# A second block table: 32 feed-forward blocks run beside the routing of the last tokens

## The chip, the cores and the metric

The kernel runs on one core of a Trainium2 chip. The metric is device time of one execution in microseconds (us), smaller is better. The engines are TensorE (PE in the rows; its weight loads are PEld), VectorE (DVE), ScalarE (ACT), GpSimd (POOL) and SyncE (SP); the last two also issue the DMAs, SP the plain ones, POOL the indirect ones. TensorE runs at one of two clocks, 1.2 or 2.4 GHz, shown as a granted clock of 0.50 or 1.00.

## What is computed

One transformer layer over 128 sequences of 64 tokens (8192 tokens, width 128): a normalised cross attention with 16 heads, then a feed-forward network in which each token is sent to one of 8 experts.

```python
x = x + xattn(_layernorm(x), ctx, ctx, Wq, bq, Wk, bk, Wv, bv, Wo, bo)
...
logits = xf @ Wr.T + br                     # xf = layernorm(x), 8 logits per token
expert_idx = jnp.argmax(logits, axis=-1)
h = relu(einsum('td,efd->etf', xf, W1) + b1[:, None, :])    # 128 -> 512
y = einsum('etf,edf->etd', h, W2) + b2[:, None, :]          # 512 -> 128
out = y[expert_idx, arange]
x = x + out
```

## The kernel before

**Stages.** Stage 1 projects q, k and v and ends near 71 us. Stage 2 does the attention, 64 tiles of 128 tokens (two sequences each), as a software pipeline written out by hand: `STEPS` = 83 steps n = 0 to 82, and in each step every engine does its part of several tiles of different age (`stage2` on TensorE and VectorE, `softmax` on ScalarE, `masks` on GpSimd). Tile m enters at step m; its output projection is added to X (L654, `x1_done`) at step m + 9. Steps 64 to 82 are the drain: no tile enters any more.

**Routing.** Eight tiles make a routing batch j = 0 to 7. For batch j the pipeline does, at step 8j + M: the seed of the inverse root on VectorE (M = 18), twelve small Newton steps on GpSimd (`newton`, M = 19 and 20), the logits' scaling and first maximum on VectorE (L586 to L593, M = 21), the one-hot choice (L598 to L604, M = 22), its running counts on TensorE (L851, L853, M = 22), the destination of every token (L612 to L619, `dest_done`, M = 23), and on GpSimd the conversion of these to integers (L418) and eight indirect DMAs that scatter the batch's rows into the DRAM tensor `rows`, sorted by expert (L425, two per step, M = 23 to 26). So batch 5 is scattered in steps 63 to 66, batch 6 in 71 to 74, batch 7 in 79 to 82. GpSimd is in order: the Newton steps of batch 7 (steps 75, 76) stand behind the scatters of batch 6.

**Table and feed-forward.** When all batches are counted, VectorE turns the counts into a table (L692 to L726, a chain of small operations on one partition, each waiting for the one before): for each of `NB` = 71 blocks of 128 rows where it starts and which expert it has. SP writes 8 blocks of padding rows behind the experts' ends (L336, L337), waits for the table and for every scatter, and loads the blocks (`load_block`, L350) into a ring `RT` of `RR` = 8; the load of block b waits until the result of block b − 8 has been written out. Per block: VectorE normalises (L734), TensorE transposes (L904, "T"), ScalarE copies (L505), TensorE does the first matmul of block b − 1 (L918, 8 instructions) and the second of block b − 2 (L931, 8), VectorE adds biases and the residual (L740, L748, L751), ScalarE copies the expert's first-layer weights (L510) and does the ReLU (L514), GpSimd scatters the result to the output (`home`, L435). Each engine's `ffn` is one stage of this pipeline, and VectorE's begins with the normalisation, which waits for the block's load (`rt_in`).

**What sets the order.** Every engine's program is in order, as written; semaphores set the waits. In a stage2 step TensorE first waits for VectorE's step before it (`x1_done`) and, at M = 21, 22 and 23, for the routing's VectorE operations (`scaled`, `hot_done`, `pos_done`).

Of the kernel before, what the change touches and what calls it, by code (L numbers as in the profile page):

```python
# [44 lines left out]
C_ID, C_TRI, C_ONE, C_OWN, C_DEN, C_SEL, C_PREF, C_BASE, C_LIM, C_BLK, C_EPS, C_1H, C_END = np.cumsum(  # L45
    [0, P, P, P, 2 * DK, GT * 64, GT * P, E, E, NT, NB, 1, ST]).tolist()
# [5 lines left out]
def constants():  # L52
# [19 lines left out]
    c[:, C_1H:C_1H + ST] = 1.5  # L72
    pad = np.zeros((P, RW), np.float32)
# [23 lines left out]
STEPS = NT - ST + M_OUT + ST // 2  # L97

# [52 lines left out]
def build(nc, x, ctxT, wts, we, w2, con, pad, ids, out):  # L151
# [6 lines left out]
    with ctx:  # L158
# [34 lines left out]
        BASE = sb("BASE", P, E)  # L193
        POS = sb("POS", P, ST + 1, E)
# [29 lines left out]
        at = 0  # L224
        PADR, at = big(at, RW)
        CMP, at = big(at, NB * E)
        TE, at = big(at, 6, E)
        TB, at = big(at, 4, NB)
        TABI, at = big(at, 2, NB)
        TABI = TABI[0:1].bitcast(i32)  # L230
        WE, at = big(at, E, WEW)
        RT, at = big(at, RR, RW)
# [8 lines left out]
        assert at <= 3 * TOK  # L241
# [36 lines left out]
        cnt_ready, tab_step, tab_ready = sem("cnt_ready"), sem("tab_step"), sem("tab_ready")  # L278
# [9 lines left out]
        def _(sp):  # L288
# [40 lines left out]

            sp.wait_ge(padr_in, 16)  # L330
            for k in range(PADS):
                sp.dma_start(rows[E * CAP + k * P:E * CAP + (k + 1) * P, :], PADR[:]).then_inc(pads_out, 16)

            sp.wait_ge(cnt_ready, 1)
# [7 lines left out]
            def load_block(s):  # L342
                whole = not isinstance(s.n, int)
                if whole or s.n < NB:
                    row = sp.value_load(TABI[0:1, 0, bass.ds(s.n, 1)], min_val=0, max_val=ROWS - P)
                    if isinstance(s.n, int) and s.n == 0:
                        for q in range(4):
                            sp.wait_ge(routed[q], 16 * NT // 4)
                    need(sp, y_out[s.r], 16 * s.it)
                    sp.dma_start(RT[:, s.r, :], rows[bass.ds(row, P), :]).then_inc(rt_in[s.r], 16)  # L350
            steps(sp, 0, NB, RR, load_block, peel=RR)


        @block.gpsimd
        def _(pool):
# [73 lines left out]
            each_step(masks)  # L429


# [6 lines left out]
            steps(pool, 0, NB, RR, home)  # L438
# [5 lines left out]
        def _(act):  # L444
# [50 lines left out]
            each_step(softmax)  # L495

            act.wait_ge(we_in, 16)
            act.wait_ge(tab_ready, 1)
            def ffn(s):
                whole = not isinstance(s.n, int)  # L500
                if whole or 1 <= s.n < NB + 1:
                    b = s.back(1)
                    act.wait_ge(bx_done, b.n + 1)
                    need(act, h_done, b.n - 1)
                    nc.scalar.copy(XT[:, b.r % 2, :], bank(b.r % 2)[:, 0:P]).then_inc(bxt_ready, 1)  # L505
                if whole or s.n < NB:
# [12 lines left out]
        def _(dve):  # L519
# [137 lines left out]
            def stage3_late(s):  # L657
# [12 lines left out]
                if j is not None:  # L670
# [301 lines left out]
```

## Time and profile before

| | |
|---|---|
| time, median of 3 runs | 535.09 us (534.26 to 535.75) |
| the profiled execution | 536.78 us |
| its span, first to last instruction | 534.9 us |
| granted TensorE clock, mean | 0.941 |
| busy: TensorE, its weight loads, VectorE, ScalarE, GpSimd | 87%, 66%, 76%, 58%, 44% of the span |

A busy share is an average over stages with different limits, so it doesn't say what a change in one stage is worth; for that the rows of that stage are read. The profiled execution's own time stands 1.7 us above the median of the three runs; its span is 0.2 us below that median.

### The profile page before, as it was taken

The numbers are of one execution on the slowest core, as the hardware profiler recorded it, in microseconds if no ns is written. First come the engines' busy times: TensorE is split into PE (matmuls) and PEld (weight loads), VectorE is DVE, ScalarE is ACT, GpSimd is POOL, SyncE is SP. The second block draws the span as 40 slices with busy tenths as digits, with TensorE's granted clock in tenths as the row PEclk, the third lists the DMA queues.
The fourth block names the chain that finished last, engine by engine and source line by source line (L and its number), as shares of the span: only waits on it lengthen the run. The fifth ranks groups of instructions, "written<-read, shape, count | busy, mean of one in ns | idle before, by whom it ended". The sixth has DMA issues, their size and how long they took to land.

```text
span 534.9 us, 19185 instructions
## 1 busy us (share of the span) xinstructions
PE 465.3 (87%) x6467; PEld 352.4 (66%) x6468; DVE 408.5 (76%) x1053; ACT 311.0 (58%) x584; POOL 235.2 (44%) x391
## 2 busy tenths in 40 slices
PE   1999968899999999999999999430499999999991
PEld 1666624566666666666666667320399999999991
DVE  5799755787998999999899895426287777777871
ACT  1577755566666666666666665000377777777770
POOL 7233311212226637365472745474245554455452
PEclk9999989999999999999999999655599999999996
DMA  8355211000011112021110106611222222222210
GB/s 260 102 151 148 70 25 18 17 18 19 19 21 40 37 23 55 17 48 35 29 49 18 48 13 219 219 40 46 73 57 74 58 67 64 68 68 65 67 56 0
DMA packets 32480, 33.74 MB, mean 63 GB/s; under 512 B 6419, under 2 KB 25750, under 8 KB 32160
## 3 DMA queue, kind: packets, MB, share of 16 engines
q1 hardware_dynamic: 28096, 24.33, 17.3%
q0 software_dynamic: 4320, 8.53, 4.8%
q8 instruction: 43, 0.70, 0.6%
q14 instruction: 21, 0.17, 0.1%
HBM read 19.10 MB, written 9.99 MB: 54 GB/s over the span
## 4 chain that ended last, share of the span: by engine, by line
PE 71%; issue 10%; DVE 10%; POOL 4%; DMA 2%; ACT 1%; SPq 1%; DVEq 0%; POOLq 0%
PE PS L918 13%; PE PS L931 12%; PE PS L809 10%; PE PS L796 10%; PE PS L879 5%; PE PS L888 4%; PE PS L780 3%; PE PS L785 3%; DVE MX L627 3%; POOL rows L425 3%; PE PS L767 3%; PE PS L833 2%; PE PS L837 2%; PE PS L904 2%; PE PS L844 1%
## 5 line engine op out<-in xcount | busy, mean ns | idle before, releaser
L410 POOL TENSOR_TENSOR VP<-BIG,C 128x128 f32<-128x128 f32 x128 | 56.2, 460 | 130.8 <-PE PS L888 127.0
L435 POOL DMA_INDIRECT out<-SB,BIG x71 | 68.9, 971 | 80.4 <-DVE SB L751 77.2
L627 DVE TENSOR_REDUCE MX<-PS 128x16 f32<-128x1024 f32 x64 | 78.2, 1222 | 29.9 <-PE PS L809 28.4
L796 PEld LDWEIGHTS PS<-C,SB 128*128 128x128 f32 x512 | 54.3, 142 | 67.5 <-ACT SB L494 34.9
L796 PE MATMUL PS<-C,SB 128*128 128x128 f32 x512 | 85.0, 289 | 6.9 <-ACT PT L482 6.6
L510 ACT COPY KM<-BIG 128x644 f32 x71 | 51.7, 729 | 55.4 <-PE PS L918 28.2
L918 PE MATMUL PS<-BIG,KM 128*128 128x128 f32 x568 | 79.7, 283 | 0.4
L494 ACT ACTIVATE SB<-SB 128x1024 f32<-128x1024 f32 x64 | 67.7, 1058 | 21.2 <-DVE SB L635 19.5
L635 DVE TENSOR_TENSOR SB<-PS,MX 128x1024 f32<-128x1024 f32 x64 | 77.4, 1209 | 1.7
L931 PE MATMUL PS<-KM,SB 128*128 x568 | 75.2, 276 | 0.6 <-ACT SB L514 0.6
L918 PEld LDWEIGHTS PS<-BIG,KM 128*128 128x128 f32 x568 | 71.8, 196 | 2.9 <-issue 1.7
L425 POOL DMA_INDIRECT rows<-X,DESTI x64 | 63.8, 996 | 22.3 <-issue 15.7
L809 PE MATMUL PS<-KM,BIG 64*64 64x512 f32 x512 | 70.6, 622 | 2.6 <-DVE SB L635 1.8
L931 PEld LDWEIGHTS PS<-KM,SB 128*128 128x128 f32 x568 | 69.1, 192 | 0.8 <-issue 0.8
L482 ACT COPY PT<-PS 128x512 f32<-128x512 f32 x64 | 37.4, 585 | 37.4 <-PE PS L796 34.9
L491 ACT COPY PT<-PS 128x512 f32<-128x512 f32 x64 | 37.5, 586 | 36.7 <-PE PS L796 36.7
L740 DVE TENSOR_TENSOR SB<-PS,KM 128x512 f32<-128x512 f32 x71 | 49.0, 691 | 11.0 <-PE PS L918 7.1
L514 ACT ACTIVATE SB<-SB 128x512 f32<-128x512 f32 x71 | 44.6, 628 | 6.6 <-DVE SB L740 6.6
L879 PE MATMUL PS<-PT,VP 128*32 128x64 f32 x2048 | 41.9, 222 | 0.0
L888 PE MATMUL PS<-PT,C 128*32 128x128 f32 x1024 | 39.9, 273 | 0.5
L879 PEld LDWEIGHTS PS<-PT,VP 128*32 128x32 f32 x2048 | 31.6, 110 | 10.6 <-issue 10.5
L369 POOL TENSOR_TENSOR X<-X,W 128x512 f32 x16 | 17.4, 1090 | 40.5 <-DVE SB L543 37.3
(108 smaller groups left out, 697.2 us busy)
## 6 DMA issues: line engine op xcount, KB each, us to landing
BIG<-rows SPq DMA_DIRECT2D x71, 66.0 KB
X<-in_x SPq DMA_DIRECT2D x16, 256.0 KB, 3.2
PT<-in_ctxT SPq DMA_DIRECT2D x16, 256.0 KB, 2.8
KM<-BIG SPq DMA_DIRECT2D x256, 16.0 KB
BIG<-in_we SPq DMA_DIRECT2D x1, 2576.0 KB, 11.4
KM<-in_w SPq DMA_DIRECT2D x1, 2048.0 KB
out<-SB,BIG POOLq DMA_INDIRECT x71
rows<-X,DESTI POOLq DMA_INDIRECT x64
```

Of the source, the lines that this page charges most:

```text
L410: last = nc.gpsimd.tensor_tensor(dst, v, own, ALU.mult)
L425: nc.gpsimd.indirect_dma_start(out=rows, out_offset=bass.IndirectOffsetOnAxis(ap=DESTI[:, t:t + 1], axis=0), in_=X[:, j * ST + t, :], in_o ...
L435: nc.gpsimd.indirect_dma_start(out=out, out_offset=bass.IndirectOffsetOnAxis(ap=RT[:, s.r, ID:ID + 1].bitcast(i32), axis=0), in_=YO[:, s.r ...
L494: nc.scalar.activation(SB[:, n % 3, :], SB[:, n % 3, :], ACT.Exp, scale=SCALE).then_inc(exp_done, 1)
L627: nc.vector.tensor_reduce(MX[:, n % 2, :], sc, axis=AX.X, op=ALU.max).then_inc(mx_done, 1)
L635: nc.vector.tensor_tensor(SB[:, n % 3].rearrange("p (h k) -> p h k", h=H), sc, MX[:, n % 2, :].unsqueeze(2).to_broadcast([P, H, SEQ]), ALU ...
L796: last = nc.tensor.transpose(bank(4)[:, i * P:(i + 1) * P], SB[:, n % 3, hp * P:(hp + 1) * P], ident)
L809: last = nc.tensor.matmul(bank(2 * (n % 2) + g)[SEQ * b:SEQ * (b + 1), :], QT[rows_g, n * P + SEQ * b:n * P + SEQ * (b + 1)], KM[rows_g, g ...
L879: nc.tensor.matmul(bank(6)[32 * c:32 * c + 32, at:at + SEQ], VP[:, m % 2, b, 2 * c + z, :], PT[:, m % 2, 2 * c + z, SEQ * b:SEQ * b + SEQ] ...
L888: last = nc.tensor.matmul(bank(5)[32 * c:32 * c + 32, at:at + P], ones[:, t, z, :], PT[:, m % 2, 2 * c + z, :], start=t == 0 and z == 0, s ...
L918: last = nc.tensor.matmul(bank(2 + b.r % 2)[:, c * P:(c + 1) * P], WS[:, b.r % 4, c * P:(c + 1) * P], XT[:, b.r % 2, :], start=True, stop= ...
L931: last = nc.tensor.matmul(bank(4 + b.r % 2)[:, 0:D], HT[:, b.r % 2, c * P:(c + 1) * P], w, start=c == 0, stop=c == FC - 1)
```

## The change

A first table is made from the counts of batches 0 to 4 alone (`J1` = 4): of each expert the blocks that are already full. Forty tiles make at least `NB1` = (40·128 − 8·127) / 128 = 32 full blocks, and the first table holds 32 of them. A second table, made when all is counted, holds the other 39. From step `F0` = 67 each step of the drain has one feed-forward stage k = n − 67 beside its own work, on every engine: TensorE does `stage2` and then `ffn`, VectorE and ScalarE `ffn` and then theirs, GpSimd `masks` and then, from step 70, one `home`. The loads of blocks 0 to 23, the paddings, the loads of blocks 24 to 31, and the rest follow one another on SP. The padding row, `WE`, `W2` and the tables have other places in `BIG`, and SP issues their loads during the attention's last steps; the constants grow by 64 columns.

```diff
+F0 = NT + 3
+J1 = 4
+NB1 = (ST * (J1 + 1) * P - E * (P - 1)) // P
...
         @block.sync
-            sp.wait_ge(s_done, NT)
-            sp.dma_start(W2, w2).then_inc(w2_in, 16)
-            sp.wait_ge(vp_done, NT)
             for r in range(2):
                 sp.wait_ge(km_in[r], 16 * H * (NG // 2))
             sp.dma_start(PADR[:], pad).then_inc(padr_in, 16)
             sp.dma_start(WE[:], we).then_inc(we_in, 16)
-
+            sp.wait_ge(s_done, NT - GT)
+            sp.dma_start(W2, w2).then_inc(w2_in, 16)
...
+            sp.wait_ge(tab_ready, 1)
+            sp.wait_ge(s_done, NT)
+            for q in range(4):
+                sp.wait_ge(routed[q], 16 * ST // 4 * (J1 + 1))
+            steps(sp, 0, 3 * RR, RR, load_block(0), peel=RR)
             sp.wait_ge(cnt_ready, 1)
             for e in range(E):
                 end = sp.value_load(CNTI[0:1, e:e + 1], min_val=0, max_val=ROWS - P)
                 sp.dma_start(rows[bass.ds(end, P), :], PADR[:]).then_inc(pads_out, 16)
-            sp.wait_ge(tab_ready, 1)
+            steps(sp, 3 * RR, NB1, RR, load_block(0))
+            sp.wait_ge(tab_ready, 2)
             sp.wait_ge(pads_out, 16 * (PADS + E))
...
+            steps(sp, NB1, NB, RR, load_block(1), peel=NB1 + RR)
...
         @block.gpsimd
-            each_step(masks)
...
-            steps(pool, 0, NB, RR, home)
+            for n in range(STEPS):
+                masks(Step(n // ST, n % ST, ST))
+                if n >= F0 + 3:
+                    k = n - F0 - 3
+                    home(Step(k // RR, k % RR, RR))
+            steps(pool, STEPS - F0 - 3, NB, RR, home)
...
         @block.vector
+                    if j == J1:
+                        nc.vector.tensor_copy(BASE1[:], POS[0:1, ST, :]).then_inc(early, 1)
...
+            def table(n):
+                if n == NT:
+                    for r in range(2):
+                        dve.wait_ge(km_in[r], 16 * H * (NG // 2))
+                    dve.wait_ge(early, 1)
+                    blocks_of(FULL, BASE1[:], 0.0)
+                    running_sum(UPTO, FULL)
+                if n == NT + 1:
+                    passed(NB1, UPTO)
...
+                if n == NT + 2:
+                    starts(NB1, GAIN)
+                    nc.vector.tensor_tensor(TABI[:, 0, 0, 0:NB1], TB[0:1, 1, 0:NB1], C[0:1, C_LIM:C_LIM + NB1], ALU.add).then_inc(tab_ready, 1)
...
+                if n == NT - ST + M_POS:
+                    dve.wait_ge(base_carry, NS + 1)
+                    nc.vector.tensor_copy(CNTI[:], BASE[0:1, :]).then_inc(cnt_ready, 1)
+                    blocks_of(ALL, BASE[0:1, :], float(P - 1))
...
+            for n in range(F0):
+                stage2(Step(n // ST, n % ST, ST))
+                table(n)
+            dve.wait_ge(pt_done, 2 * NT)
+            dve.wait_ge(vp_done, NT)
+            for n in range(F0, STEPS):
+                k = n - F0
+                ffn(Step(k // RR, k % RR, RR))
+                stage2(Step(n // ST, n % ST, ST))
+                table(n)
+            steps(dve, STEPS - F0, NB + 3, RR, ffn, tail=3)
...
         @block.tensor
+            for n in range(F0, STEPS):
+                k = n - F0
+                stage2(Step(n // ST, n % ST, ST))
+                if k == 2:
+                    pe.wait_ge(rd_done, NG)
+                ffn(0)(Step(k // RR, k % RR, RR))
+            steps(pe, STEPS - F0, NB1, RR, ffn(0))
```

On GpSimd, the end of the program's routing part before: the last inverse root (to X), the conversion and the eight scatters of batch 7, and after them the homes.

```order
L390 TENSOR_TENSOR X<-YY,Y 128x8
L418 CAST DESTI<-DEST 128x8
L425 DMA rows<-X,DESTI 67456x132 x8
L136 UNCONDITIONAL_BRANCH
L136 ISA
L435 DMA out<-SB,BIG 8192x128
```

The same place now (L450 is a home, L443 a scatter).

```order
L408 TENSOR_TENSOR X<-YY,Y 128x8
L450 DMA out<-SB,BIG 8192x128 x3
L436 CAST DESTI<-DEST 128x8
L443 DMA rows<-X,DESTI 67456x132 x2
L450 DMA out<-SB,BIG 8192x128
L443 DMA rows<-X,DESTI 67456x132 x2
L450 DMA out<-SB,BIG 8192x128
L443 DMA rows<-X,DESTI 67456x132 x2
L450 DMA out<-SB,BIG 8192x128
L443 DMA rows<-X,DESTI 67456x132 x2
L450 DMA out<-SB,BIG 8192x128 x4
```

Three homes stand ahead of the conversion (those of blocks 6 to 8) and three among the eight scatters, then that of block 12 and the rest; batch 6, ahead of this, has four homes among its scatters and behind them, and one between the halves of the next inverse root.

On VectorE, the end of step 69 and the beginning of step 70 before: the attention's last operations on a tile (L651, L654, L664), then the one-hot choice of batch 6 (L598 to L604).

```order
L651 TENSOR_TENSOR OT<-PS,NUM 128x128
L654 TENSOR_TENSOR X<-PS,X 128x128
L664 BN_STATS STAT<-X 128x6
L598 TENSOR_TENSOR LG<-PREF,C 128x64
L600 TENSOR_REDUCE TOP<-LG 128x8
L604 TENSOR_TENSOR HOT<-LG,TOP 128x64
```

The same place now (L683 to L696 are the attention's, L765 and L766 a piece of the second table, L793 normalises a block, L799 adds the first bias, L807 and L810 the second bias and the residual, L628 to L634 are the choice).

```order
L683 TENSOR_TENSOR OT<-PS,NUM 128x128
L686 TENSOR_TENSOR X<-PS,X 128x128
L696 BN_STATS STAT<-X 128x6
L765 TENSOR_TENSOR BIG<-BIG 1x8
L766 TENSOR_SCALAR BIG<-BIG 1x8
L793 TENSOR_SCALAR BIG<-BIG 128x128
L799 TENSOR_TENSOR SB<-PS,KM 128x512
L807 TENSOR_TENSOR SB<-PS,KM 128x128
L810 TENSOR_TENSOR SB<-SB,BIG 128x128
L628 TENSOR_TENSOR LG<-PREF,C 128x64
L630 TENSOR_REDUCE TOP<-LG 128x8
L634 TENSOR_TENSOR HOT<-LG,TOP 128x64
```

Ahead of each of the three routing parts now stands a feed-forward stage: a normalisation that waits for a load, a bias that waits for TensorE's first matmul of two blocks before, and a residual that waits for TensorE's second matmul of three blocks before.

On SP, where the loads of blocks 8 to 23 (a loop) end and the paddings begin (L350 loads a block, L362 writes a padding, L361 reads where).

```order
L350 DMA BIG<-rows 128x132
L140 REGISTER_ALU
L140 COMPARE_AND_BRANCH
L361 TENSOR_LOAD CNTI
L361 ISA x2
L362 ISA
L362 DMA rows<-BIG 128x132
```

Before, the eight paddings stood ahead of the first load of a block; now they stand between the loads of blocks 23 and 24.

## Rows read from the trace of the kernel before

**Rows 1.** Busy time by stretch of the drain; the clock is the column behind POOL.

```profile
340.00:360.00 20.00, 8.58 (x41) 7.19 (x41) 6.43 (x33) 1.12 (x3) 9.86 (x18) 0.50 0.23 66
360.00:381.00 21.00, 0.47 (x9) 0.42 (x9) 9.19 (x31) 0.73 (x1) 10.10 (x19) 0.50 0.18 56
```

**Rows 2.** Chain of waits that ended last, around the start of the feed-forward.

```profile
358.30 0.98 POOL rows L425
...
376.78 2.30 DMA rows<-X,DESTI
380.44 1.95 DMA BIG<-rows
```

**Rows 3.** Timeline, GpSimd's routing of batches 6 and 7 (start, duration, what).

```profile
341.46 0.21 POOL L390 TENSOR_TENSOR X<-YY,Y 128x8 f32<-128x8 f32 x1
...
349.23 1.02 POOL L425 DMA_INDIRECT rows<-X,DESTI  x1 [0.93 <-POOL DESTI L418]
...
358.30 0.98 POOL L425 DMA_INDIRECT rows<-X,DESTI  x1 [0.31 <-issue]
...
362.38 0.21 POOL L390 TENSOR_TENSOR X<-YY,Y 128x8 f32<-128x8 f32 x1
```

**Rows 4.** Timeline, VectorE in the drain: seed, choice, destination, table.

```profile
334.94 0.17 DVE L680 TENSOR_SCALAR HALF<-VAR 128x8 f32<-128x8 f32 x1
...
341.81 0.22 DVE L586 TENSOR_TENSOR PREF<-PS,X 128x64 f32<-128x64 f32 x1 [3.36 <-POOL X L390]
...
347.74 0.22 DVE L619 TENSOR_REDUCE DEST<-LG 128x8 f32<-128x64 f32 x1
...
364.36 0.23 DVE L604 TENSOR_TENSOR HOT<-LG,TOP 128x64 bf16<-128x64 f32 x1
...
366.10 0.22 DVE L619 TENSOR_REDUCE DEST<-LG 128x8 f32<-128x64 f32 x1
...
366.93 0.68 DVE L705 TENSOR_TENSOR BIG<-BIG,C 1x512 f32<-1x512 f32 x1
```

**Rows 5.** Timeline, TensorE's part of an even step of the drain.

```profile
344.11 0.80 PE L833 MATMUL PS<-RD,C 128*128 128x128 f32 x2 [0.21 <-DVE X L654]
...
345.13 0.86 PE L844 MATMUL PS<-W,X1T 128*128 128x8 f32 x4
```

**Rows 6.** Timeline, SP's paddings and first load, and VectorE's first normalisation.

```profile
367.84 8.94 SPq L337 DMA_DIRECT2D rows<-BIG  x8
...
379.31 0.37 SPq L350 DMA_DIRECT2D BIG<-rows  x1
...
381.14 0.35 DVE L734 TENSOR_SCALAR BIG<-BIG 128x128 f32<-128x128 f32 x1 [6.97 <-DMA BIG<-rows]
```

**Rows 7.** Timeline, TensorE's first blocks (T of block 0, first matmuls) and block 5's.

```profile
381.63 0.45 PE L904 MATMUL PS<-C,BIG 128*128 128x128 f32 x1 [16.42 <-DVE BIG L734]
...
383.09 1.91 PE L918 MATMUL PS<-BIG,KM 128*128 128x128 f32 x8
...
391.32 0.27 PE L904 MATMUL PS<-C,BIG 128*128 128x128 f32 x1
...
391.43 1.06 PE L918 MATMUL PS<-BIG,KM 128*128 128x128 f32 x8
```

**Rows 8.** Windows around the start of the feed-forward, for the clock.

```profile
385.00:386.00 1.00, 1.00 (x7) 1.00 (x6) 0.95 (x2) 0.23 (x1) 0.00 (x0) 0.50 0.21 57
...
387.00:388.00 1.00, 1.00 (x12) 1.00 (x11) 0.79 (x2) 0.65 (x2) 0.00 (x0) 1.00 0.32 72
```

**Rows 9.** Timeline, homes of blocks 0, 5 and 24, and the load of block 8.

```profile
389.17 0.97 POOL L435 DMA_INDIRECT out<-SB,BIG  x1 [11.42 <-DVE SB L751]
...
391.59 0.35 SPq L350 DMA_DIRECT2D BIG<-rows  x1
...
398.64 0.97 POOL L435 DMA_INDIRECT out<-SB,BIG  x1 [0.92 <-DVE SB L751]
...
436.57 0.97 POOL L435 DMA_INDIRECT out<-SB,BIG  x1 [0.85 <-DVE SB L751]
```

**Rows 10.** Page, costliest groups: all homes.

```profile
L435 POOL DMA_INDIRECT out<-SB,BIG x71 | 68.9, 971 | 80.4 <-DVE SB L751 77.2
```

More of the change, by code:

```diff
@@ L193, in build @@
         BASE = sb("BASE", P, E)
+        BASE1 = sb("BASE1", 1, E)
+        DONE = sb("DONE", 1, E + 1)
         POS = sb("POS", P, ST + 1, E)
@@ L337, in _ @@
                 sp.dma_start(rows[bass.ds(end, P), :], PADR[:]).then_inc(pads_out, 16)
-            sp.wait_ge(tab_ready, 1)
+            steps(sp, 3 * RR, NB1, RR, load_block(0))
+            sp.wait_ge(tab_ready, 2)
             sp.wait_ge(pads_out, 16 * (PADS + E))
[L342 to L351, printed above, removed]
+            for q in range(4):
+                sp.wait_ge(routed[q], 16 * NT // 4)
+            steps(sp, NB1, NB, RR, load_block(1), peel=NB1 + RR)
         @block.gpsimd
@@ L934, in _, with ffn, stage, expert @@
-            steps(pe, 0, NB + 2, RR, ffn, peel=RR, tail=2)
+            def ffn(part):
+                def stage(s):
+                    whole = not isinstance(s.n, int)
+                    def expert():
+                        return pe.value_load(TABI[0:1, part, 1, bass.ds(s.back(2).n, 1)], min_val=0, max_val=E - 1)
+                    if whole or s.n < NB:
+                        transpose_rows(s)
+                    if whole or 1 <= s.n < NB + 1:
+                        b = s.back(1)
+                        pe.wait_ge(bxt_ready, b.n + 1)
+                        pe.wait_ge(ws_ready, b.n + 1)
+                        need(pe, hb_done, b.n - 1)
+                        for c in range(FC):
+                            last = nc.tensor.matmul(bank(2 + b.r % 2)[:, c * P:(c + 1) * P], WS[:, b.r % 4, c * P:(c + 1) * P],
+                                                    XT[:, b.r % 2, :], start=True, stop=True)
+                            if c == 1 and (whole or s.n >= 2):
+                                ex = expert()
+                        last.then_inc(h_done, 1)
+                    elif s.n >= 2:
+                        ex = expert()
+                    if whole or s.n >= 2:
+                        b = s.back(2)
+                        pe.wait_ge(h_ready, b.n + 1)
+                        need(pe, yx_done, b.n - 1)
+                        for c in range(FC):
+                            w = W2[:, bass.ds(ex, 1), c, :].rearrange("p a d -> p (a d)")
+                            last = nc.tensor.matmul(bank(4 + b.r % 2)[:, 0:D], HT[:, b.r % 2, c * P:(c + 1) * P], w,
+                                                    start=c == 0, stop=c == FC - 1)
+                        last.then_inc(y_done, 1)
+                return stage
@@ new lines, in _ @@
+            pe.wait_ge(zero_row, 2)
+            for n in range(F0):
+                stage2(Step(n // ST, n % ST, ST))
+            pe.wait_ge(sub_done, NT)
+            pe.wait_ge(pt_ready, 2 * NT)
+            pe.wait_ge(w2_in, 16)
+            pe.wait_ge(tab_ready, 1)
+            for n in range(F0, STEPS):
+                k = n - F0
+                stage2(Step(n // ST, n % ST, ST))
+                if k == 2:
+                    pe.wait_ge(rd_done, NG)
+                ffn(0)(Step(k // RR, k % RR, RR))
@@ L938 @@
+            steps(pe, STEPS - F0, NB1, RR, ffn(0))
+            for k in range(NB1, NB1 + 2):
+                ffn(0)(Step(k // RR, k % RR, RR))
+            pe.wait_ge(tab_ready, 2)
+            steps(pe, NB1 + 2, NB + 2, RR, ffn(1), tail=2)
 def kernel(x, ctx_1024, L0_xattn_Wq, L0_xattn_bq, L0_xattn_Wk, L0_xattn_bk, L0_xattn_Wv, L0_xattn_bv,
```

179 lines of the change are left out of this document (88 added, 91 removed).

## The prediction

> **What bounds the kernel now.** I read the windows of the drain first. From 340 to 381 us TensorE does 9 us of work, VectorE 16, GpSimd 20, and the granted clock is 0.50 [rows 1]: nobody is full, so a chain of waits sets the time. The chain of waits names it: scatters on GpSimd, their landing (2.30 us), the first load of a block (1.95 us) [rows 2]. The timeline gives its links. The inverse root of batch 6 is ready at 341.67 (341.46 + 0.21), its first scatter starts at 349.23, the eighth at 358.30, one each 1.30 us ((358.30 − 349.23) / 7). The Newton steps of batch 7 queue behind them and end at 362.59, 3.3 us after the eighth scatter's end [rows 3]. The choice of batch 7 is a destination at 366.32 [rows 4], eight more scatters follow, and block 0 is normalised at 381.14 [rows 6]. From there TensorE sets the pace: the home of block 5 starts at 398.64, that of block 24 at 436.57 [rows 9], 2.00 us a block. I follow block 24, since it turns out to be the place where the changed kernel is back in that steady state. From its home to the span's end it is 98.3 us (534.9 − 436.57). The sum is made in this execution; its span is 0.2 us below the median of the runs, so a difference is added to 535.09.
>
> **The change, part by part.**
>
> *The early table.* Nine of its twelve operations stand in steps 64 and 65, where VectorE waits for TensorE; without that cover they cost some 2.3 us. The last three follow the seed of step 66, which ends at 335.11 [rows 4]. A 512-element operation took 0.68 us [rows 4]; two of 256 at about 0.4 and one of 32 at about 0.2 end at 336.2. SP needs 1.1 us to read an entry and issue (paddings stand 1.22 us apart, (8.94 − 0.37) / 7), and 1.83 us from issue to the normalisation (379.31 to 381.14) [rows 6]: block 0 is normalised at 339.1 and transposed at 339.6, 42 us earlier than at 381.63 [rows 7]. SP has nothing else to do by then. The earlier loads of `W2` and `WE` delay nobody, since the last K spread stands ahead of them; 64 more constants are 32 KB at the start, 0.1 us. The copy of the counts in step 55 is one operation of eight elements, at most 0.2 us.
>
> *The routing of batch 6 now stands behind feed-forward stages.* Each engine is in order, and the three parts of a choice lie in three successive steps, so each part waits for a stage. At half clock T and the first matmul take 2.2 us and the second 1.9 (eight instructions took 1.91 at 0.50), at full clock 1.3 and 1.0 (1.06) [rows 7, 8]. TensorE's own part of a drain step is 1.9 us at half clock (344.11 to 345.99) [rows 5]. From 339.1: normalisation, reciprocal and attention on VectorE to 340.8; TensorE's step 68 to 342.8, T and first matmul to 345.0; first bias on VectorE 0.7, so the choice begins at 345.8 instead of 341.81 [rows 4]. TensorE, which waits for its first operation, does step 69 from 346.3 to 347.9 and stage 2 to 352.0; residual 0.7, one-hot 0.75: 353.4. Counts 0.6, stage 3 at full clock 2.3, residual 0.7, destination 0.8: 357.9, and 359.7 at half clock. I take 358.2. Bounds: 353.4 with full clock throughout (off 357.9: 1.0 in step 68, 0.9 in stage 1, 0.8 in step 69, 1.8 in stage 2) and 360. Before it was 347.96 [rows 4]: 10 us are given back already, since the inverse root, ready at 341.67, waits for a matmul.
>
> *GpSimd takes twelve transfers a batch, not eight.* First scatter 1.3 us after the destination (347.96 to 349.23) [rows 3, 4]; eight scatters and four homes at 1.30, 15.6; Newton 3.3; the home between its halves 1.3. A home's own time, 971 ns [rows 10], is that of a scatter (980) [rows 3], so I give both the same spacing. Inverse root of batch 7: 358.2 + 21.5 = 379.7, before 362.59. TensorE has finished what it may do (step 76) some 6 us earlier, so I take half clock for what comes next, as it was all through the drain's waits before [rows 1].
>
> *The routing of batch 7.* From 379.7: 0.5 to TensorE's release, stage 10 at half clock 4.1, residual 0.7, one-hot 0.75, counts 0.65, stage 11 4.1, residual and destination 1.5: 392.0, which is 12.3 us, against 3.7 before (362.59 to 366.32) [rows 3, 4]. With full clock in both stages it is 8.7.
>
> *Eight scatters and four homes again*: 392.0 + 1.3 + 15.6 = 408.9, when GpSimd comes to the home of block 13. Meanwhile homes come at one in 3.9 us, and a load waits for the home of eight blocks before, so TensorE goes at that pace through blocks 17 to 20.
>
> *The paddings.* They follow the load of block 23 on SP, and that load needs the home of block 15: 408.9 + 2.6 = 411.5, and 2.4 us more until it can be issued (389.17 to 391.59) [rows 9]: 413.9. Eight paddings and the load of block 24 at 1.22: 424.9. Before, the paddings lay beside the scatters and cost nothing; now VectorE's normalisation of block 24 waits behind them, and the later parts of blocks 22 and 23 queue behind it. Without them block 24 would be loaded some 8 us earlier, of which TensorE, done with stage 23 near 419, would use 7.
>
> *Block 24 onward.* Load to transpose 2.3 (379.31 to 381.63) [rows 6, 7], transpose to home 7.3 in steady state (391.32 to 398.64) [rows 7, 9], and 2.5 for a restart at half clock: in the trace the clock rises between 386 and 387, after some 4 to 5 us at half pace [rows 8]. 424.9 + 12.1 = 437.0, against 436.57. With 0.1 for the constants the sum is +0.5 us. The first 24 blocks start 42 us earlier and end at the old time: batch 7's destination is 25.7 us late (10.2 by batch 6, 6.9 by GpSimd's homes, 8.6 by the stages of steps 77 and 78), and its scatters, the paddings and the restart take the rest. Predicted: 535.09 + 0.5 = **535.6 us**.
>
> *A rule weighed against a row.* GpSimd's transfers now run beside VectorE's normalisations and biases. In the trace they already do in the feed-forward: 71 homes took 971 ns in the mean [rows 10], and a scatter while VectorE waited 980 [rows 3]; nothing is longer. The Trainium skill (SBUF — State Buffer, "SBUF: two separate sides") says that an indirect transfer of GpSimd can't write its descriptors while VectorE runs an instruction that takes both ports of their shared pair, and starts after it. By that rule the transfers would grow; by the rows they don't, and the sum goes by the rows.
>
> **Rivals.**
>
> *A, faster: the stages on the routing's path run at full clock.* The work now added to TensorE could hold the clock up from step 68 on. For it: in steady blocks the clock is 1.00 [rows 8]. Against: it is 0.50 through all of 340 to 381, with TensorE busy 43% of one half [rows 1], and TensorE still waits before steps 69 and 77. Batch 6 at 353.4 (−4.8), batch 7 −3.6: GpSimd reaches block 13 at 400.5, 8.4 earlier: 527.2. It decides from 1.6 us on, when batch 7's destination comes before 390.
>
> *B, slower: half clock through steps 71 to 76.* Then these steps take 5 to 5.7 us instead of 2 to 3, and GpSimd's homes of blocks 4 and 5 wait for their residuals: the inverse root of batch 7 comes 3.4 us later, and batch 6 is at 360 instead of 358.2: +5.2, 540.8. For it: the clock of the drain before. Against: six stages there follow without a wait of the routing, and in such a stretch the clock rose [rows 8].
>
> *C: the change does what it says.* Sixteen stages run beside the routing without lengthening it: 16 · 2.0 = 32 us less, 503. Against: every home is 1.3 us on the engine that ends the chain, and the order on VectorE and TensorE puts a stage ahead of each part of the choice.
>
> *D, slower: GpSimd's transfers lengthen beside VectorE.* If each of the 24 on the chain waited for one normalisation, 0.35 us [rows 6]: 8.4 us, 544.0; decided from 0.1 us each. The homes' mean [rows 10] speaks against it.
>
> **How the numbers follow.** The forecast, parity, has 0.42; A 0.26, B 0.22, C 0.06, D 0.04. A change of 0.3%, 1.6 us, is about what a measurement of this kernel can tell from none. Of the forecast's share 0.29 lie within it, 0.07 below and 0.06 above (its own range, 532 to 539, is that of the two choices' clocks); A gives 0.24 faster and 0.02 the same, B 0.20 slower and 0.02 the same, C is faster, D slower. Faster 0.37, same 0.33, slower 0.30. The range reaches to A's time and to B's, 527 to 541: outside are C, D, and small parts of A and B.
>
> **What would show it.** Block 0's transpose near 339.6; destinations of batches 6 and 7 (the operation on VectorE behind L642) near 358 and 392; the first of the homes that stand without scatters between them near 409; a gap of some 11 us on SP between the loads of blocks 23 and 24 with the paddings in it, and TensorE idle for about 7 us there; home of block 24 near 437; granted clock 0.50 from step 77 to 79. If the destinations lie several us earlier, A was right; if TensorE is full at half clock through steps 71 to 76, B; if homes or scatters grow past 1.1 us, D. What would make it wrong: a wait that I placed on the chain and that other work covers, above all the paddings, or an early table that comes later than 336 because the drain's first steps have no slack.

## The result and the profile after

The changed kernel takes 531.0 us (median of 7 runs, 529.22 to 532.63) against 535.75 (7 runs): ratio 0.9905, 95% interval 0.988 to 0.9929. Predicted was 535.6, parity. The profiled execution took 529.22 us, its span is 527.3 us.

The 32 blocks of the title are those of the first table: 16 stages stand in the drain, and 12 blocks were home when the routing's last scatter was issued.

VectorE's timeline of the changed kernel answers to [rows 4, 6]: the seed of step 66, the normalisation of block 0, the first operation of a choice (L616) and the destinations (L651) of batches 6 and 7, the normalisation of block 24.

```profile
331.57 0.17 DVE L712 TENSOR_SCALAR HALF<-VAR 128x8 f32<-128x8 f32 x1
336.05 0.38 DVE L793 TENSOR_SCALAR BIG<-BIG 128x128 f32<-128x128 f32 x1 [3.20 <-DMA BIG<-rows]
342.23 0.21 DVE L616 TENSOR_TENSOR PREF<-PS,X 128x64 f32<-128x64 f32 x1
352.28 0.22 DVE L651 TENSOR_REDUCE DEST<-LG 128x8 f32<-128x64 f32 x1
374.19 0.22 DVE L616 TENSOR_TENSOR PREF<-PS,X 128x64 f32<-128x64 f32 x1 [7.10 <-POOL X L408]
385.16 0.22 DVE L651 TENSOR_REDUCE DEST<-LG 128x8 f32<-128x64 f32 x1
419.86 0.35 DVE L793 TENSOR_SCALAR BIG<-BIG 128x128 f32<-128x128 f32 x1 [6.60 <-DMA BIG<-rows]
```

The seed of step 66 (batch 6's, since 66 = 8·6 + 18; the texts written ahead of the runs call it batch 7's) comes at 331.57, before anything of the change is on a path, and at 334.94 in [rows 4]. So the two spans can't be subtracted as they stand; I count from the seed's end (331.74, 335.11). The profile of the kernel before, taken once more, has it at 332.44; the experiments below, with the same program ahead of it, between 332.2 and 335.8:

```profile
332.44 0.17 DVE L680 TENSOR_SCALAR HALF<-VAR 128x8 f32<-128x8 f32 x1
```

From the seed's end to the span's end the two profiles of before take 199.8 and 199.9 us (534.9 − 335.11, 532.5 − 332.61), the changed kernel 195.6. These 4.2 us agree with the medians' 4.75.

GpSimd's timeline after answers to [rows 3, 9]: last Newton operation of batches 6 and 7, their first scatters, homes of blocks 13, 20, 21 and 24.

```profile
338.11 0.21 POOL L408 TENSOR_TENSOR X<-YY,Y 128x8 f32<-128x8 f32 x1
353.81 0.98 POOL L443 DMA_INDIRECT rows<-X,DESTI  x1 [0.92 <-POOL DESTI L436]
373.85 0.21 POOL L408 TENSOR_TENSOR X<-YY,Y 128x8 f32<-128x8 f32 x1
386.70 0.98 POOL L443 DMA_INDIRECT rows<-X,DESTI  x1 [0.93 <-POOL DESTI L436]
402.34 0.97 POOL L450 DMA_INDIRECT out<-SB,BIG  x1 [0.30 <-issue]
414.08 0.97 POOL L450 DMA_INDIRECT out<-SB,BIG  x1 [0.93 <-DVE SB L810]
422.15 0.97 POOL L450 DMA_INDIRECT out<-SB,BIG  x1 [7.10 <-DVE SB L810]
429.85 0.97 POOL L450 DMA_INDIRECT out<-SB,BIG  x1 [0.93 <-DVE SB L810]
```

Homes 20 and 21 lie 8.1 us apart, where 1.9 is the pace: a hole in the middle of the feed-forward. The chain of waits after goes straight through it: a home lands (block 12), SP issues four loads and eight paddings, the load of block 24 lands.

```profile
401.06 2.58 DMA out<-SB,BIG
403.81 0.35 SPq L350
...
407.38 0.35 SPq L350
...
408.68 0.37 SPq L362
...
418.01 1.83 DMA BIG<-rows
```

TensorE after answers to [rows 7]: it waits for the early table ahead of step 67, 8.2 us for the inverse root of batch 7, then does T, first and second matmul of step 77 at the slow pace, and later waits 5.9 us for block 24. Stage 2's two matmuls (344.32, 345.99) and the last one of step 78 (382.31) are shown for the clock.

```profile
333.17 0.46 PE L903 MATMUL PS<-RD,C 128*128 128x128 f32 x2 [2.41 <-DVE BIG L763]
...
344.32 1.83 PE L979 MATMUL PS<-BIG,KM 128*128 128x128 f32 x8
345.99 1.05 PE L992 MATMUL PS<-KM,SB 128*128 x8
...
374.63 0.45 PE L964 MATMUL PS<-C,BIG 128*128 128x128 f32 x1 [8.18 <-issue]
374.87 1.93 PE L979 MATMUL PS<-BIG,KM 128*128 128x128 f32 x8
376.59 1.91 PE L992 MATMUL PS<-KM,SB 128*128 x8
...
382.31 1.61 PE L992 MATMUL PS<-KM,SB 128*128 x8
...
420.34 0.47 PE L964 MATMUL PS<-C,BIG 128*128 128x128 f32 x1 [5.90 <-DVE BIG L793]
```

Windows after, to be read beside [rows 1, 8]; the clock is the column behind POOL. It is 1.00 again from 346 on, through the second half of stage 2 and stages 3 to 9, falls in the wait for batch 7, and is 0.50 in most of the two stages behind it (the window from 382 to 384 has 0.63).

```profile
336.00:338.00 2.00, 0.79 (x2) 0.49 (x3) 1.95 (x6) 0.61 (x2) 1.45 (x8) 0.50 0.31 68
344.00:346.00 2.00, 2.00 (x12) 2.00 (x11) 1.23 (x6) 1.03 (x3) 0.00 (x0) 0.52 0.00 0
346.00:348.00 2.00, 1.83 (x18) 1.74 (x16) 1.55 (x5) 0.87 (x2) 0.00 (x0) 1.00 0.01 4
...
372.00:374.00 2.00, 0.00 (x0) 0.00 (x0) 0.00 (x0) 0.00 (x0) 1.58 (x7) 0.50 0.08 33
...
413.00:420.00 7.00, 1.44 (x13) 1.25 (x12) 0.40 (x2) 0.99 (x3) 1.12 (x2) 0.83 0.25 73
```

The page after, homes and scatters, answers to [rows 10]:

```profile
L450 POOL DMA_INDIRECT out<-SB,BIG x71 | 69.2, 975 | 79.6 <-DVE SB L810 73.2
...
L443 POOL DMA_INDIRECT rows<-X,DESTI x64 | 63.7, 995 | 22.3 <-issue 15.3
```

### The profile page after: what moved, and what is told of

Same layout as the page of the kernel before. It is cut to its first block, busy times and chain, and to the rows that moved or that the text cites. A ratio compares the mean times of both kernels' runs of the same rounds, so it can differ in the third digit from the quotient of the medians.

```text
span 527.3 us, 19080 instructions
## 1 busy us (share of the span) xinstructions
PE 467.8 (89%) x6467; PEld 354.7 (67%) x6468; DVE 408.1 (77%) x1066; ACT 313.3 (59%) x584; POOL 235.8 (45%) x391
## 4 chain that ended last, share of the span: by engine, by line
PE 70%; DVE 12%; issue 9%; SPq 3%; DMA 2%; ACT 2%; POOL 1%; DVEq 0%; POOLq 0%
PE PS L979 12%; PE PS L992 11%; PE PS L866 10%; PE PS L879 10%; PE PS L949 5%; PE PS L958 4%; DVE MX L659 3%; PE PS L850 3%; PE PS L855 3%; PE PS L837 3%; PE PS L903 2%; PE PS L907 2%; PE PS L964 2%; PE PS L914 2%; PE PS L841 1%
## 5 line engine op out<-in xcount | busy, mean ns | idle before, releaser
L450 POOL DMA_INDIRECT out<-SB,BIG x71 | 69.2, 975 | 79.6 <-DVE SB L810 73.2
L866 PEld LDWEIGHTS PS<-C,SB 128*128 128x128 f32 x512 | 53.6, 140 | 66.6 <-ACT SB L514 35.0
L866 PE MATMUL PS<-C,SB 128*128 128x128 f32 x512 | 83.9, 286 | 7.1 <-ACT PT L502 6.8
L979 PE MATMUL PS<-BIG,KM 128*128 128x128 f32 x568 | 83.7, 290 | 0.6 <-issue 0.2
L514 ACT ACTIVATE SB<-SB 128x1024 f32<-128x1024 f32 x64 | 67.7, 1058 | 20.8 <-DVE SB L667 19.1
L992 PE MATMUL PS<-KM,SB 128*128 x568 | 77.8, 281 | 0.6 <-ACT SB L531 0.6
L979 PEld LDWEIGHTS PS<-BIG,KM 128*128 128x128 f32 x568 | 75.0, 201 | 3.5 <-issue 2.9
L443 POOL DMA_INDIRECT rows<-X,DESTI x64 | 63.7, 995 | 22.3 <-issue 15.3
L992 PEld LDWEIGHTS PS<-KM,SB 128*128 128x128 f32 x568 | 71.5, 198 | 1.1 <-issue 1.0
L879 PE MATMUL PS<-KM,BIG 64*64 64x512 f32 x512 | 69.5, 614 | 2.6 <-DVE SB L667 1.8
L531 ACT ACTIVATE SB<-SB 128x512 f32<-128x512 f32 x71 | 44.6, 628 | 25.0 <-DVE SB L799 24.7
L799 DVE TENSOR_TENSOR SB<-PS,KM 128x512 f32<-128x512 f32 x71 | 49.0, 690 | 13.0 <-PE PS L979 10.0
L949 PEld LDWEIGHTS PS<-PT,VP 128*32 128x32 f32 x2048 | 31.5, 109 | 10.6 <-issue 10.6
L964 PE MATMUL PS<-C,BIG 128*128 128x128 f32 x71 | 20.9, 295 | 19.5 <-DVE BIG L793 10.2
```

Source lines behind the costliest of these rows:

```text
L443: nc.gpsimd.indirect_dma_start(out=rows, out_offset=bass.IndirectOffsetOnAxis(ap=DESTI[:, t:t + 1], axis=0), in_=X[:, j * ST + t, :], in_o ...
L450: nc.gpsimd.indirect_dma_start(out=out, out_offset=bass.IndirectOffsetOnAxis(ap=RT[:, s.r, ID:ID + 1].bitcast(i32), axis=0), in_=YO[:, s.r ...
L514: nc.scalar.activation(SB[:, n % 3, :], SB[:, n % 3, :], ACT.Exp, scale=SCALE).then_inc(exp_done, 1)
L866: last = nc.tensor.transpose(bank(4)[:, i * P:(i + 1) * P], SB[:, n % 3, hp * P:(hp + 1) * P], ident)
L879: last = nc.tensor.matmul(bank(2 * (n % 2) + g)[SEQ * b:SEQ * (b + 1), :], QT[rows_g, n * P + SEQ * b:n * P + SEQ * (b + 1)], KM[rows_g, g ...
L949: nc.tensor.matmul(bank(6)[32 * c:32 * c + 32, at:at + SEQ], VP[:, m % 2, b, 2 * c + z, :], PT[:, m % 2, 2 * c + z, SEQ * b:SEQ * b + SEQ] ...
```

## The experiments

All times in the table but the first column are us behind the end of the seed of step 66 in the run's profiled execution: end of the destinations of batches 6 and 7 (D6, D7) and of batch 7's last Newton operation (root 7), start of the homes of blocks 13 and 24, end of the span.

| run | median, us (runs) | D6 | root 7 | D7 | home 13 | home 24 | end |
|---|---|---|---|---|---|---|---|
| before | 535.75 (7) | 12.8 | 27.5 | 31.2 | 79.3 | 101.5 | 199.8 |
| predicted | 535.6 | 23.1 | 44.6 | 56.9 | 73.8 | 101.9 | 200.2 |
| changed | 531.0 (7) | 20.8 | 42.3 | 53.6 | 70.6 | 98.1 | 195.6 |
| pads_moved | 525.1 (6) | 21.5 | 43.1 | 53.0 | 69.9 | 91.2 | 188.6 |
| routing_first | 531.98 (9) | 19.5 | 42.2 | 50.5 | 68.2 | 97.6 | 195.0 |
| both | 525.22 (6) | 21.3 | 44.8 | 52.6 | 70.1 | 90.2 | 187.7 |
| hold_clock | 533.87 (12) | 21.4 | 43.0 | 55.2 | 72.2 | 100.6 | 198.1 |
| hold_clock30 | 531.34 (6) | 21.4 | 43.0 | 51.3 | 68.2 | 96.9 | 194.4 |
| hold_clock6 | 529.32 (5) | 17.2 | 38.8 | 50.0 | 67.1 | 94.8 | 192.5 |
| pads_clock30 | 521.99 (6) | 20.6 | 42.1 | 50.4 | 67.4 | 88.2 | 185.7 |
| start71 | 528.89 (5) | 13.7 | 31.4 | 42.4 | 65.8 | 94.1 | 192.0 |
| start71_pads | 522.69 (5) | 13.7 | 31.5 | 42.8 | 66.0 | 88.1 | 185.9 |
| start71_pads_clock | 520.75 (5) | 13.7 | 31.4 | 40.9 | 64.7 | 88.8 | 186.5 |
| start75_pads | 527.45 (5) | 13.4 | 28.0 | 39.2 | 69.6 | 91.8 | 189.8 |
| start80_pads | 526.8 (5) | 13.4 | 28.0 | 31.8 | 70.2 | 92.4 | 190.6 |
| start80_pads_first | 523.64 (6) | 13.4 | 28.0 | 31.8 | 66.9 | 89.0 | 187.2 |

The kernel before stood at 535.8 to 537.2 beside them.

**The seed.** Kernel: before, once more.

> The kernel before once more, for its profile. In the profile of the changed kernel the seed of batch 7 in step 66 came at 331.57 us and in that of before at 334.94, ahead of anything that the change adds to the path. If that is run to run (theory), this profile has the seed anywhere between 331 and 335, and the difference of the medians (4.75 us) holds none of it. If the change itself made the attention earlier (rival), it is at 334.9 within 0.3 again, and 3.4 of the 4.75 us come from there.

The first held (332.44). So the 3.4 us between the two first profiles are run to run, and the terms below are counted from the seed.

**The paddings.**

`pad_end(e)` reads an expert's end and issues its padding.

```diff
-            steps(sp, 0, 3 * RR, RR, load_block(0), peel=RR)
-            sp.wait_ge(cnt_ready, 1)
-            for e in range(E):
-                pad_end(e)
+            for b in range(3 * RR):
+                load_block(0)(Step(b // RR, b % RR, RR))
+                if b >= max(RR - 1, STEPS - F0) and ended < E:
+                    ...
+                    for e in range(ended, ended + 2):
+                        pad_end(e)
+                    ended += 2
```

> The eight paddings are issued two behind each of the loads of blocks 16 to 19, where SP waits for homes 3.9 us apart, and no longer between the loads of blocks 23 and 24. Theory (the paddings lie on the path that sets the end): TensorE's 5.9 us without work ahead of block 24 disappear with the restart behind it; homes follow at 2.0 us a block from that of block 20 (414.0), that of block 24 comes at about 422 in place of 429.85, and the time falls by 6 to 8.5 us, to 523 to 525. Rival (other work covers the paddings, the pace of homes and loads sets block 24 anyway): within 1.6 us of the changed kernel's 531.0.

525.1 us, ratio 0.9808 [0.9778, 0.9839]: 5.9 under the changed kernel, and from the seed the end comes 6.9 earlier, with D7 and home 13 within 0.7 of where they were. The hole is gone: where TensorE was busy 1.44 of 7 us (413 to 420, above), it is busy 6.88.

```profile
413.00:420.00 7.00, 6.88 (x59) 6.51 (x58) 5.03 (x14) 5.14 (x10) 3.58 (x4) 1.00 0.21 67
```

Shown: the paddings lay on the path that sets the end. They cost 5.9 us by the medians and 6.9 by the profiles, 0.7 of which stands at home 13 already; the prediction gave 7.

**VectorE's order.**

```diff
                 k = n - F0
-                ffn(Step(k // RR, k % RR, RR))
                 stage2(Step(n // ST, n % ST, ST))
                 table(n)
+                ffn(Step(k // RR, k % RR, RR))
```

> In the drain's steps VectorE does its attention and routing part first and the feed-forward stage behind it; everything else as in the changed kernel. Theory (each part of a choice loses time because it stands behind a stage on VectorE): the destinations of batches 6 and 7 come earlier by 2.6 and, measured from the inverse root, 2.9 us; home of block 13 5.5 us earlier, time about 525.5. Rival (TensorE's own order is what delays the choice, since its counts stand behind the same stage): each destination at most 1 us earlier, time 529 to 531.

531.98 us, no gain. Batch 7's choice is 2.9 us shorter, as the theory had it (8.4 behind the root, 11.3 before), and batch 6's 1.3. How much of this is the order stays open: in this profile the clock also rose sooner (0.75 in the window from 342 and 0.87 in that from 380, where the changed kernel has 0.50), and in pads_moved, with the old order, batch 7's choice took 10.0. And GpSimd converts later: a home stands ahead of the conversion, and its residual now comes behind the destination (which ends at 382.94).

```profile
383.03 0.98 POOL L450 DMA_INDIRECT out<-SB,BIG  x1 [4.11 <-DVE DEST L651]
384.00 0.22 POOL L436 CAST DESTI<-DEST 128x8 int32<-128x8 f32 x1
```

Home 13 gains 2.4, not 5.5, and the end 0.6. Between the two lies a landing: the home that SP waited for took 4.15 us to land, in the changed kernel 2.58 (above).

```profile
400.66 4.15 DMA out<-SB,BIG
```

With the paddings moved as well:

> Stages from step 67, paddings two behind each of the loads of blocks 16 to 19, and VectorE's order with the routing first. In the run with that order alone the destination of batch 7 came 2.2 us earlier from the seed and the home of block 13 2.4, and then a home's landing of 4.15 us and the paddings took it back. Theory (the routing's chain sets the pace until block 17): 1.5 to 2.5 us under the 525.1 of the moved paddings alone, 522.6 to 523.6. Rival (the gain is lost to GpSimd's homes, which then wait for residuals that come later): 524.5 to 526.

525.22 us, as the rival has it: no gain. Root 7 comes 23.5 us behind D6 instead of 21.6. As above a home stands ahead of the conversion, and one home waits 1.1 us for its residual. But in this profile the clock fell again amid the stages, with TensorE busy (the window from 356 below; from 374 and from 386 too), so what the order is worth at a steady clock is not shown.

```profile
356.00:358.00 2.00, 2.00 (x11) 2.00 (x11) 0.40 (x3) 0.73 (x1) 1.21 (x2) 0.50 0.04 8
```

**The clock behind the wait for batch 7.**

```diff
                 if j is not None:
+                    if j == NS - 1:
+                        pe.wait_ge(num_kept, NT)
+                        pe.wait_ge(x1t_ready, 4 * NS)
+                        for _ in range(56):
+                            nc.tensor.matmul(bank(6)[:, 0:P], WO, C[:, C_TRI:C_TRI + P], start=True, stop=True)
                     pe.wait_ge(scaled, j + 1)
```

> Adds 56 multiplications of 128x128 on TensorE whose result nobody reads, between step 76 and its wait for batch 7's scaled logits (8.2 us without work in the changed kernel). Theory (half clock in the two stages on batch 7's path is what the waits still cost): the granted clock is 1.00 from 374 on, the two stages take 2.2 us each in place of 3.9 and 3.6, the destination of batch 7 comes 2.5 to 3 us earlier behind the inverse root (8.4 to 8.8 us in place of 11.3), and the time falls by as much, to about 528.3. Rival (the handovers between the engines set these stages, not the clock): under 1 us, time 530 to 531.

533.87 us, a miss of my own making: the 56 took 12.67 us and outlasted the wait.

```profile
369.35 12.67 PE L899 MATMUL PS<-C,W 128*128 128x128 f32 x112
```

With 30 of them:

> The same as the run with 56 unread multiplications, with 30: one takes 0.226 us (12.67 us for 56), so 30 fill 6.8 of the 8.2 us that TensorE waits, and end before batch 7's logits are scaled. Theory (half clock in the stages of steps 77 and 78 is a term of batch 7's path): granted clock 1.00 from 374 on, stages of 2.1 and 2.3 us, destination of batch 7 8.3 us behind its inverse root in place of 11.3, home of block 13 3 us earlier from the seed of batch 7, time 528 to 529.5. Rival (handovers set these stages): destination 10.5 us or more behind the inverse root, time 530.5 to 531.5.

They end at 377.5, 1.4 us before the stage starts, and the stage runs at full pace (1.31 and 1.06 instead of 1.93 and 1.91):

```profile
370.67 6.86 PE L899 MATMUL PS<-C,W 128*128 128x128 f32 x60
378.95 0.33 PE L969 MATMUL PS<-C,BIG 128*128 128x128 f32 x1 [1.42 <-DVE PREF L616]
379.12 1.31 PE L984 MATMUL PS<-BIG,KM 128*128 128x128 f32 x8
380.26 1.06 PE L997 MATMUL PS<-KM,SB 128*128 x8
```

D7 comes 8.3 us behind the root, which is the theory here; the prediction gave 8.7 for full clock. So the slow clock cost batch 7 3.0 us in the changed kernel's profile. Of these, 2.4 reach home 13 and 1.2 the end; the median, 531.34, shows nothing. It is not always 3.0: in pads_moved, with the same program on TensorE, the clock rose ahead of the second stage, and D7 came 10.0 behind the root. The first matmul of that stage, which took 1.91 us in the changed kernel:

```profile
383.97 1.26 PE L985 MATMUL PS<-BIG,KM 128*128 128x128 f32 x8
```

Where the paddings are out of the way the gain does reach the end:

> Stages from step 67, the paddings moved, and the 30 unread multiplications ahead of the wait for batch 7's scaled logits. Theory (with the paddings off the path, what batch 7's destination gains reaches the end): destination 8.3 us behind the inverse root in place of 10, home of block 24 1.5 to 2.5 us earlier from the seed than with the paddings alone (91.2), end 186 to 187 behind the seed (188.6), time 522.5 to 523.6. Rival (loads and landings of homes take it back, as they took half of it without the moved paddings): end 187.5 to 188.6, time 524 to 525.5.

521.99 us, home 24 and the end 3.0 us earlier than with the paddings alone, 0.9 of it by an earlier D6 of that execution and 1.7 by batch 7's choice (8.3 for 10.0): the theory, with the median 0.5 under its range.

**The clock ahead of batch 6.** 10, 5, 3 and 5 such multiplications in TensorE's waits of steps 67 to 69 (into bank 3).

```diff
+            pe.wait_ge(sub_done, NT)
+            unread(10)
             pe.wait_ge(tab_ready, 1)
             for n in range(F0, STEPS):
                 k = n - F0
+                if k == 1:
+                    unread(3)
                 stage2(Step(n // ST, n % ST, ST))
+                if k == 0:
+                    unread(5)
...
+                    if j == NS - 2:
+                        unread(5)
                     pe.wait_ge(scaled, j + 1)
```

> The changed kernel with 23 unread multiplications of 128x128 in TensorE's waits of steps 67 to 69 (10 before the early table, 5 before the first transpose, 3 before step 68, 5 before batch 6's scaled logits; 0.226 us each at full clock). Theory (the half clock that I assumed for these steps is a real term, and it was only on the path for part of the time): granted clock 1.00 from 334 to 350, batch 6's destination 18.0 to 19.5 us behind the seed in place of 20.8 to 21.5, and the span's end up to 1.5 us nearer to the seed than 195.6. Rival (this stretch is a sum of handovers between engines, and the clock is no part of it): destination 20.5 or more behind the seed.

The clock is 1.00 from 332 to 370, and D6 comes at 17.2 instead of 20.8, earlier than the theory's range; the end comes 3.1 nearer to the seed, where the theory allowed 1.5, time 529.32 (ratio 0.9855 [0.9833, 0.9877]).

```profile
344.00:346.00 2.00, 2.00 (x20) 2.00 (x19) 1.81 (x7) 1.26 (x3) 0.00 (x0) 1.00 0.24 63
```

**Fewer stages beside the routing.** `F0 = NT + 7` begins them in step 71 (12 in the drain).

> Feed-forward stages begin in step 71 instead of 67: 12 stages in the drain, not 16. Theory (the routing's chain sets block 24, each stage and each home ahead of a part of the routing is paid there): batch 6's destination back at 12.9 us behind the seed of batch 7 (20.8 in the changed kernel), the inverse root of batch 7 at 31.5 (42.3), batch 7's destination at 42.8 (53.6), the eighth scatter's neighbours at 60; block 13's home 3 to 5 us earlier in spite of four homes more to come; time 526 to 528.5. Rival (TensorE's work that is not done in the drain has to be done later, 2.0 us a block): four blocks, 8 us slower, 539.

528.89 us (0.9851 [0.9832, 0.9869]), not 539, and 0.4 above the theory's range. D7 is 11.2 us earlier, home 13 4.8, the end 3.6. With the paddings moved:

> Stages from step 71, and the eight paddings two behind each of the loads of blocks 12 to 15. Theory: with the paddings off the path the pace from block 17 on is TensorE's, and it begins earlier by what the routing's chain is shorter: about 4.7 us under the 525.1 of the moved paddings alone, 519 to 522. Rival (four blocks at 2.0 us come back): 533.

522.69 us (0.9723 [0.9702, 0.9743]), 0.7 above the theory's range. With 14 unread multiplications besides:

> Stages from step 71, the paddings moved, and 14 unread multiplications (3.2 us) ahead of the wait for batch 7's scaled logits, where TensorE waits 3.8 us. Theory: stages of steps 77 and 78 at full clock, destination 8.3 us behind the inverse root in place of 11.3, end 183 to 184.5 behind the seed (185.9), time 520 to 521.5 (522.7 without). Rival (what comes earlier there waits for the homes anyway): end 185 to 186, time 522 to 523.5.

520.75 us (0.9706 [0.9679, 0.9733]), the best median, but in its profile the end is 0.6 later than without them and D7 only 9.6 behind the root: that the multiplications help here is not shown. They held the clock through the wait and the first stage, but it fell in the second, whose matmuls took 1.76 and 1.91 us; the second:

```profile
371.81 1.91 PE L1003 MATMUL PS<-KM,SB 128*128 x8
```

Beginning still later, `F0 = NT + 11` and `NT + 16`:

> Stages from step 75, paddings two behind each of the loads of blocks 8 to 11. Theory: batch 6 and the inverse root of batch 7 as before the change (12.9 and 27.5 behind the seed), only batch 7's choice behind stages: destination at 36 to 39, home of block 24 at 87 to 90, end 185 to 188 behind the seed, time 521 to 524. Rival: five stages fewer than from step 71, 10 us more, 532.

> Stages begin only in step 80, behind batch 7's destination, so three instead of 16 run in the drain and none stands ahead of a part of the routing; eight blocks are loaded early, the paddings follow the load of block 7. Theory (what counts is how early batch 7's scatters end and how few homes are still to come then; stages ahead of the routing earn nothing): batch 7's destination 31.2 us behind the seed as before the change, blocks 0 to 7 beside its scatters, first home at 43 to 45, home of block 24 at 87 to 89, span's end 184 to 188 behind the seed (188.6 with stages from step 67 and the same paddings, 185.9 from step 71), time 521 to 524. Rival (blocks computed beside the routing are what the change gains): nine stages fewer than from step 71 at 1.9 us are 17 us more, 203 behind the seed, time 539.

527.45 and 526.8 us: far from the rivals' 532 and 539, but some 3 us above the theory. In the latter only the first two paddings follow the load of block 7; SP issues a further pair ahead of each of the loads of blocks 9 to 11, which come 3.5 us apart while homes come at 1.28:

```profile
380.06 0.37 SPq L350 DMA_DIRECT2D BIG<-rows  x1
381.19 1.56 SPq L359 DMA_DIRECT2D rows<-BIG  x2
383.51 0.49 SPq L350 DMA_DIRECT2D BIG<-rows  x1
...
386.97 0.37 SPq L350 DMA_DIRECT2D BIG<-rows  x1
```

In the former pairs of paddings stand between the loads too, and those of blocks 9 to 12 come 3.3 to 4.7 us apart; what that costs there was not tested. With stages from step 80 and all eight paddings behind the load of block 7:

> Stages from step 80, and all eight paddings between the loads of blocks 7 and 8, where SP has 12 us to wait for the first home. Theory (in the run with stages from step 80 the pairs of paddings spread the loads of blocks 8 to 11 to 3.4 us apart and cost what was missing): loads of blocks 8 to 11 follow at 1.2 to 1.4 us, home of block 24 at 87 to 89 behind the seed (92.4), end at 185 to 187 (190.6), time 521.5 to 523.5 (526.8). Rival (TensorE's later start is what costs there): end 189.5 to 191 behind the seed, time 526 to 528.

523.64 us, the end 187.2 behind the seed: the theory to within 0.2. The paddings lie beside the scatters, and the first home starts after their end.

```profile
368.24 8.18 SPq L362 DMA_DIRECT2D rows<-BIG  x8
...
379.03 0.97 POOL L450 DMA_INDIRECT out<-SB,BIG  x1 [0.30 <-issue]
```

So a kernel that does three stages in the drain instead of 16, and none ahead of a part of the routing, is faster than the changed kernel, 523.6 against 531.0. Most of this is the place of the paddings (16 stages with the paddings moved: 525.1). What it keeps of the change is that the first blocks no longer wait for the routing's last scatters: its first home starts 43.4 us behind the seed, before it was 54.1 (389.17 − 335.11).

## Why the prediction was wrong

Its chain was nearly right link by link; three of its sizes were not. In stretches, predicted and measured: seed to D6 23.1 and 20.8; D6 to root 7 21.5 and 21.6; to D7 12.3 and 11.3; to home 13 16.9 and 17.0; to the load of block 24 16.0 and 15.7; to its home 12.1 and 11.8; to the end 98.3 and 97.5. Sum of the differences −4.5, the whole miss (4.6) but for rounding.

- **The step that failed: "The routing of batch 6 now stands behind feed-forward stages", taken at 358.2 (23.1 behind the seed; measured 20.8).** Half of the miss, in two terms. The larger is the links themselves, TensorE's parts and the handovers, each 0.1 to 0.5 us too long. In pads_moved the clock went as the sum has it, half through stage 2 and full in stage 3, and D6 came at 21.5, where the sum's 357.9 is 22.8; at full clock throughout the sum gave 18.3 (353.4 − 335.11), the run with the clock held 17.2. So 1.1 to 1.3 us were counted too long at either clock. The smaller is the clock: the prediction took 0.3 above its 357.9 for stage 3, and in the changed kernel's profile the clock rose already between stage 2's two matmuls (0.52 in the window before 346, 1.00 behind it), which makes the other 0.7. It does not rise at the same place each time: with the same program up to there, D6 came at 20.6 and 20.8 and, with the rise behind stage 2, at 21.4 to 21.5. The clock's price over this stretch, 4.8 us by the prediction's bounds, is 3.4 to 4.3 by the runs. Pads_moved, the second matmul of stage 2 and the first of stage 3:

```profile
348.80 1.91 PE L998 MATMUL PS<-KM,SB 128*128 x8
...
352.47 1.26 PE L985 MATMUL PS<-BIG,KM 128*128 128x128 f32 x8
```

- **"The routing of batch 7", 12.3**, was 1.0 too long. At full clock it was 0.4 too long (8.3, where the prediction had 8.7), and the clock rose within the second stage's last matmul (1.61 us for 1.91), 0.3 more; the rest is not traced. That it goes at half clock was right for this profile, but not for pads_moved (10.0).
- **From home 24 to the end, 98.3**, was taken over from before as it stood, and was 0.9 too long. All of it lies behind the start of the last home: 7.9 us to the end of the span, before 8.8 (534.9 − 526.10). With stages from steps 71, 75 and 80 it is 8.2, 8.5 and 8.8; the cause stays open. The last homes, before and after:

```profile
526.10 0.97 POOL L435 DMA_INDIRECT out<-SB,BIG  x1 [0.81 <-DVE SB L751]
519.43 0.97 POOL L450 DMA_INDIRECT out<-SB,BIG  x1 [0.81 <-DVE SB L810]
```

- **Rival A** was right on neither batch. Ahead of batch 6 the clock was 0.50 from 336 to 346, and D6 came midway between the forecast and A; batch 7's stages went at 0.50 for the most part. D7 came 3.3 us earlier than forecast (53.6 for 56.9), past the point from which A decides, but mostly for other reasons than A's, and the time ended between the two.
- **GpSimd's twelve transfers a batch, the paddings and the hole of TensorE** (5.9 us; 7 predicted) came as worked out; pads_moved and the late starts show them to be on the path. One size is right by a near tie: the sum reaches the paddings through the home of block 15, the profile's chain through that of block 12 and four loads one behind another.
- **B** is refuted by the clock, 1.00 from 346 to 366. **C**: D7 is 22.4 us later than before. **D**: homes took 975 ns in the mean and scatters 995, before 971 and 996. The prediction's "nothing is longer" is not so: single scatters took up to 1.18 us before, and the longest transfer after took 1.16, but none of these beside the normalisation of a block. By the rule of the Trainium skill (SBUF — State Buffer, "SBUF: two separate sides") a transfer that meets a VectorE instruction with both ports of the shared pair can't write its descriptors until that ends. Twenty transfers of the changed kernel overlap a normalisation, and took 976 ns in the mean and at most 1.02 us: no such wait shows.
- **The early table** came at 332.85, 1.1 behind the seed as worked out (336.2 − 335.11), but not for nothing: TensorE waits 2.41 us for it ahead of step 67, a wait that the sum doesn't have. The first normalisation came 4.3 us behind the seed (4.0 predicted), later than that wait's end; no run tells whether the wait costs anything.

## What to carry to other kernels

When work is moved beside a chain of small operations on in-order engines, count what it puts ahead of each link: here 16 stages cost the routing 22 us. With the paddings moved, 12 stages (522.7) and three (523.6, all paddings together) were faster than 16 (525.1). Short DMAs in a queue between two loads that something waits for are worth a look of their own: moving eight of them earned more than the whole change. And where a stretch of small work falls on either clock, sum it at both clocks and give the range: the place at which the clock rises differs from run to run.

## What was not expected of the hardware

- Unread multiplications in a wait held the granted clock at 1.00 across it, and the work behind them ran at full pace: 3.0 and 3.6 us shorter routing for 30 and 23 of them. With 14 of them in start71_pads_clock it fell a stage later.
- The clock can fall with work at hand: in `both` it fell within a window that TensorE filled (372 to 374: busy 2.00 of 2.00 us, clock 0.66, and 0.50 in the next), behind one that it filled by half (0.99).
- The attention ahead of the change ends up to 4 us apart from one execution to the next (seed from 331.6 to 335.8; in the two profiles of the kernel before 332.4 and 334.9), as much as the whole effect. Counting from a common event took that out.
- A home lands 2.3 to 4.2 us after its start when homes follow at 1.28 us (2.32, 2.58, 3.22, 4.15 in four runs); what sets it stays open. From home 13 to the load of block 24, behind the paddings, the changed kernel took 15.7 us, hold_clock6 16.4, hold_clock30 16.6 and routing_first 17.2.
